# Block transposes that read every second of 64 columns, in two instructions a tile, with eight DMAs a chunk

### What does this kernel compute?

```python
xn = _layernorm(x, axis=-1)
# attention
qkv = jnp.einsum('bsd,od->bso', x, w_qkv)          # q, k get rotary embedding
logits = jnp.einsum('bqhd,bkhd->bhqk', q, k) * scale
attn = jax.nn.softmax(logits.astype(jnp.float32), axis=-1)
out = jnp.einsum('bhqk,bkhd->bqhd', attn, v)
return jnp.einsum('bso,do->bsd', out.reshape(B, S, H * D), w_out)
# whole layer
x = x + attention(xn, w_qkv, w_out) + ffn(xn, up_kernel, up_bias, down_kernel, down_bias)
```

### What was edited?

Before, one transpose turns the 1024 columns of a tile: for each block of 128 keys it takes every fourth key, 32 of them, four times (`b` from 0 to 3). After, each 128 keys are two halves of 64, and a transpose turns one half of each of them, every second key, 32 of them, twice. Two instructions make a tile, and a DMA moves 64 partitions of `keys_first` instead of 128.

```diff
-CHUNK_MOVES = QUADS
+CHUNK_MOVES = 2 * QUADS
...
                 for a in range(QUADS):
-                    sp.dma_start(keys_first[:, slot, a].rearrange("p j x -> p (j x)"),
-                                 turned_blocks[a * QUAD:(a + 1) * QUAD, slot].rearrange("p b j t q -> p b (j t q)")
-                                 ).then_inc(keys_moved[n % 4], 16)
+                    for half in range(2):
+                        sp.dma_start(keys_first[half * (P // 2):(half + 1) * (P // 2), slot, a].rearrange("p j x -> p (j x)"),
+                                     turned_blocks[a * QUAD:(a + 1) * QUAD, slot, 2 * half:2 * half + 2].rearrange(
+                                         "p b j t q -> p b (j t q)")).then_inc(keys_moved[n % 4], 16)
...
                 dve.wait_ge(probs_ready, (i * 16 + k) * 2 + n + 1)
-                nc.vector.transpose(turned_blocks[:, k % 2, :, :, n, :].rearrange("p b j q -> p j b q"),
-                                    probs[:, (2 * k + n) % 4, :].rearrange("p (j q b) -> p j b q", b=QUADS, q=QUAD)
-                                    ).then_inc(blocks_turned, 1)
+                for half in range(2):
+                    keys = probs[:, (2 * k + n) % 4, :].rearrange("p (j h q b) -> p h j b q", h=2, q=QUAD, b=2)[:, half]
+                    last = nc.vector.transpose(turned_blocks[:, k % 2, 2 * half:2 * half + 2, :, n, :].rearrange("p b j q -> p j b q"), keys)
+                last.then_inc(blocks_turned, 1)
```

### What did one profiled run look like?

The page is one execution under the profiler, slowest core; times in us unless marked ns, Lnnn a source line. Parts: engine busy times, 40 slices in busy tenths (PEclk is TensorE's granted clock), DMA queues, the critical chain, the costliest instruction groups (busy, mean ns, idle before and its releaser), DMA issues. The chain is left out here.

```text
span 2730.8 us, 40497 instructions
## 1 busy us (share of the span) xinstructions
PE 2531.5 (93%) x12656; PEld 2175.5 (80%) x12656; DVE 2368.9 (87%) x2697; ACT 1350.1 (49%) x2518; POOL 1836.3 (67%) x1480
## 2 busy tenths in 40 slices
PE   5998999999899999989999998999999899999899
PEld 4887878878787888878788787878878787887688
DVE  7989889898988989898898989889898988989866
ACT  5544544545454455445445454544545454554333
POOL 6677767767776776777677677767767776776222
PEclk9999999999999999999999999999999999999999
DMA  3555545546654555556555554646555455554651
GB/s 104 125 131 120 132 110 134 127 116 168 150 132 110 136 130 120 129 120 162 136 138 127 116 137 111 138 112 165 135 138 136 112 132 119 130 124 103 163 196 62
DMA packets 217340, 354.16 MB, mean 130 GB/s; under 512 B 21456, under 2 KB 79056, under 8 KB 217040
## 3 DMA queue, kind: packets, MB, share of 16 engines
q1 hardware_dynamic: 217296, 353.66, 53.9%
HBM read 66.26 MB, written 18.87 MB: 31 GB/s over the span
## 5 line engine op out<-in xcount | busy, mean ns | idle before, releaser
L687 DVE STREAM_TRANSPOSE turned_blocks<-probs 128x1024 f32<-128x1024 f32 x512 | 1013.8, 2021 | 25.3 <-DVE mx_inv L776 9.9
L905 PE MATMUL o_ps<-keys_first,v_rows 128*128 128x256 f32 x4096 | 979.6, 394 | 0.0
L581 ACT ACTIVATE probs<-s_ps,neg_max 128x1024 f32<-128x1024 f32 x512 | 571.4, 1116 | 802.3 <-DVE neg_max L679 797.5
L905 PEld LDWEIGHTS o_ps<-keys_first,v_rows 128*128 128x128 f32 x4096 | 803.4, 200 | 114.9 <-DMA keys_first<-turned_blocks 0.2
L905 PE MATMUL s_ps<-seq_parts 128*128 128x512 f32 x3072 | 829.5, 407 | 13.9 <-ACT probs L581 11.1
L679 DVE TENSOR_REDUCE neg_max<-s_ps 128x1 f32<-128x1024 f32 x512 | 617.6, 1221 | 227.0 <-PE s_ps L905 227.0
L459 POOL TENSOR_TENSOR rope_a<-rope_a,cos 128x512 f32<-128x512 f32 x253 | 327.6, 1295 | 610.0 <-ACT rope_b L573 609.9
L905 PEld LDWEIGHTS s_ps<-seq_parts 128*128 128x128 f32 x3072 | 575.9, 188 | 133.4 <-ACT probs L581 12.0
L905 PE MATMUL slot_ps<-seq_parts,w_parts 128*128 128x512 f32 x1512 | 387.9, 392 | 1.6 <-ACT probs L573 1.6
L464 POOL TENSOR_TENSOR rope_a<-rope_a,rope_b 128x512 f32<-128x512 f32 x253 | 331.3, 1309 | 19.8
L466 POOL TENSOR_TENSOR seq_parts<-rope_a,seq_parts 128x512 fp32r<-128x512 f32 x253 | 328.1, 1297 | 19.8
(11 more groups left out here) (109 smaller groups left out, 2135.9 us busy)
## 6 DMA issues: line engine op xcount, KB each, us to landing
keys_first<-turned_blocks SPq DMA_DIRECT2D x1024, 256.0 KB, 4.6
w_raw<-in_w_qkv SPq DMA_DIRECT2D x96, 256.0 KB, 4.1
seq_parts<-xnt_parts SPq DMA_DIRECT2D x14, 1024.0 KB, 9.3
wo_raw<-in_w_out SPq DMA_DIRECT2D x64, 128.0 KB, 3.4
y<-in_x SPq DMA_DIRECT2D x16, 256.0 KB, 4.3
ln_x<-in_x SPq DMA_DIRECT2D x16, 256.0 KB, 3.9
xnt_parts<-ln_hi SPq DMA_DIRECT2D x16, 256.0 KB, 4.1
xnt_parts<-ln_lo SPq DMA_DIRECT2D x16, 256.0 KB, 3.9
```

The lines of the kernel that those rows point to most:

```text
L581: nc.scalar.activation(probs[:, k2 % 4, :], s_ps[k2 % 2][:, :], ACT.Exp, bias=neg_max[:, col:col + 1], accum_out=row_sum[:, col:col + 1]). ...
L687: nc.vector.transpose(turned_blocks[:, k % 2, :, :, n, :].rearrange("p b j q -> p j b q"), probs[:, (2 * k + n) % 4, :].rearrange("p (j q ...
L905: ins = nc.tensor.matmul(out, w, m, start=(n == 0), stop=(n == len(terms) - 1))
```

### What were the times without the change?

| | |
|---|---|
| median of 3 runs | 2743.87 us (2742.72 to 2746.14) |
| profiled execution: its time, its span | 2732.64 us, 2730.8 us |
| TensorE busy | 2531.5 us (93%) |
| VectorE busy | 2368.9 us (87%) |
| GpSimd busy | 1836.3 us (67%) |
| ScalarE busy | 1350.1 us (49%) |
| mean granted TensorE clock | 0.969 |
| DMAs of the blocks to `keys_first` | 1024 of 256 KB, 613 ns each on the issuing queue, 4.6 us to landing (medians) |
| all DMA queues | 354.16 MB in 217340 packets, 53.9% of 16 engines |

### What was expected?

In attention TensorE and VectorE were taken to limit the kernel in turns. Shorter waits (76 us) and a fuller clock (32 us) sum to 108 us, less 2 for new frictions, giving 2638 us, between 2585 and 2710.

### Did it help?

The kernel now needs 3.3% less time.

| | before | after |
|---|---|---|
| median | 2743.3 us (4 runs) | 2651.25 us (2650.27 to 2651.99, 4 runs) |
| ratio to before | | 0.9667 (95% interval 0.965 to 0.9684) |
| profiled span | 2730.8 us | 2648.5 us |
| TensorE busy | 2531.5 us | 2489.9 us |
| TensorE not busy (span less busy) | 199.3 us | 158.6 us |

The kernel is 92 us faster by the medians. The two profiled spans differ by 82.3 us, since the profiled execution of the kernel before, at 2732.64 us, was faster than all four that stand behind its median. These 82.3 us split evenly: TensorE has 40.7 us less without work, and its unchanged 12656 matmuls are busy for 41.6 us less.

A forecast was written before the change was run, and what follows sets the result against it.

The forecast's parts named there:

- The wide step is what makes the transpose slow.: VectorE's transposes in attention: reads 8 instead of 16 bytes apart give back 0.8 us a tile, 1.6 a step.
- its way to a slower kernel: VectorE's float32 transpose costs two cycles a column whatever its step; about 2757 us; chance of slower 0.15.
- TensorE's wait for `o_lo`: TensorE in attention, around LayerNorm: the waits for `o_lo`, 79.2 us in all, go.
- TensorE's wait for `ln_xn`: TensorE at LayerNorm: the 65.7 us wait mostly stays; gives back 1.6 us less the part moving over from `o_lo`.
- Next to nothing new stands in the way.: Whole kernel: new frictions cost 2 us, taken off the 108 us sum.
- TensorE waits 76 us less.: TensorE's waits for `o_lo` and `ln_xn` in 16 rounds: some 4.7 of 9 us a round come back, 76 us.
- The fuller clock gives 32 us.: TensorE, with fewer gaps, keeps its full clock longer: about 2 us a round, 32 us.
- The total.: Whole kernel: a sum of 108 us, less 2 for new frictions, giving 2638 us.
- Eight DMAs a chunk fit before the matmuls that read them.: Moves to `keys_first`: eight issue in about 4.9 us at 613 ns each, within about 15 us before the matmuls.

### Why was the prediction right, and where it missed?

The prediction was 2638 us (2585 to 2710), faster; the measured time was 2651.25 us, a ratio of 0.9667 (0.965 to 0.9684). The main cause of the gain is the distance between the float32 columns that VectorE's transpose reads. With one instruction a tile and four moves a chunk as before, but reads 8 bytes apart instead of 16, the transpose fell from 2021 to 1230 ns and the kernel took 2652.94 us, ratio 0.9677; with adjacent columns read, and nothing else changed, it was 1230 ns again and 2650.31 us, ratio 0.9666. Two instructions a tile with reads still 16 bytes apart made the kernel about 1% longer (2773.33 us, ratio 1.0106), and eight moves alone changed nothing (2740.65 us, ratio 1.0001).

- *The wide step is what makes the transpose slow.* Right. The split of the duration was off: from instructions of 512 and 1024 columns the narrow read costs (1230 - 670) / 512 = 1.09 ns a column and the wide one (2021 - 1073) / 512 = 1.85 ns, a factor of 1.7 and not 2, and each instruction has 110 to 125 ns beside its columns. So a tile in two instructions took 1.36 us where 1.2 us was predicted, and a second instruction costs about twice the 60 ns that the prediction gave it in its way to a slower kernel. The CAST that served as the model (0.93 ns a column) was no measure of it. The Trainium skill (SBUF — State Buffer, Specifications) asks for two hits in each 16-byte line for full bandwidth; the traces agree on which side each step falls: 4 and 8 bytes both gave 1230 ns, 16 bytes 2021.
- *TensorE's wait for `o_lo` (the low part of the attention output, which VectorE computes behind its transposes) goes.* Right: of 79.2 us of TensorE's time, 0.1 us was left in attention, since `o_lo` now stands behind 2.7 us of transposes a step and no longer behind 4 us.
- *TensorE's wait for `ln_xn` (LayerNorm's output, at the end of a chain of small VectorE operations) stays mostly but gives some back.* This step failed. It rose from 65.7 to 83.8 us. VectorE did come to the chain earlier: it starts 0.9 us before TensorE runs out of work, against 0.05 us in the kernel before. But the chain then ran beside all five rotary operations of GpSimd instead of three, and took 6.4 instead of 4.4 us. Three of its four two-column operations lasted 1.1 to 1.2 us, each ending with a GpSimd operation, and both products for `ln_xn` 1.4 us, where 0.16 and 0.41 us are the times with GpSimd idle. With the rotary work of that moment cut to 16 of 512 columns the wait was 10.4 us, and with the same work held back until `ln_xn` was written it was 9.9 us and the kernel took 2598.79 us. The Trainium skill (SBUF — State Buffer, Terms) describes a port pair that VectorE and GpSimd hold in turn for a whole instruction; the traces fit that for these operations, while the transposes, from 656 to 716 ns, and the maxima, from 1181 to 1226 ns, show no sign of it.
- *Next to nothing new stands in the way.* This was sized too small, 2 us. TensorE now gets to the scores of a new head before GpSimd has the rotated queries or keys: 25.4 us, 1.7 us a round, where it was 0.9 us in all.
- *TensorE waits 76 us less.* This is the term that was sized too large. These waits took 145 us before and 109 us after, 36 us less in attention; over the whole span TensorE's idle time fell by 41 us. The 76 us are already less than the 79.2 of the wait for `o_lo` alone, so the sum let the wait for `ln_xn` grow by some 3 us, although the words promised a gain there; it grew by 18.1 us, and the new wait took 24.5 us more.
- *The fuller clock gives 32 us.* The size was about right. Before, there were two stretches a round in which the granted clock fell below 2.4 GHz, one behind the wait for `o_lo` (0.83 in the mean of 10 us) and one behind LayerNorm (0.66). The first is gone, the second stays at 0.68. By the mean granted clocks the loss went from (1 - 0.969) x 2730.8 = 85 us to (1 - 0.979) x 2648.5 = 56 us, an estimate of 29 us. TensorE's busy time for the same matmuls fell by 41.6 us; where the other 13 us come from no run shows.
- *The total.* That it came within 14 us is in part luck. The waits gave 33 us less than forecast. About 10 us of that came back in the busy time, more than the forecast gave the clock, and another 10 us lie between the two medians but not between the two profiled spans.
- *Eight DMAs a chunk fit before the matmuls that read them.* Right: 601 ns each on the issuing queue, 2.7 us to landing, and no wait of TensorE for `keys_first` in the list of waits.

VectorE was relieved of 321 us of busy time and the kernel of 92. The rest was never on the path: in an ordinary step TensorE already worked without a gap, and VectorE's time there turned into its own waiting, for the scores (222 to 333 us) and for ScalarE's `o_hi` (2 to 124 us).

### What carries over to other kernels?

Look at the distance in bytes between neighbouring elements of a slow VectorE read, and not only at its count: for this float32 transpose, 8 bytes instead of 16 was worth more than the second instruction cost, and 4 brought nothing more. Other operations and types were not measured. Price the gain by the waits that end at that engine, and then ask which engine it will newly run beside; here the same small operations lasted seven times as long beside GpSimd. If an engine's short chain is what others wait for, try holding back the neighbour's long operations for that moment: a single wait on GpSimd took the kernel from a ratio of 0.9667 to 0.951, though 39.4 us of waiting came back elsewhere.

### What did the runs show of the hardware that was not expected?

- A float32 transpose of 1024 columns takes 1230 ns with reads 4 or 8 bytes apart and 2021 ns with reads 16 bytes apart; one of 512 columns takes 670 ns with reads 8 bytes apart and 1073 ns with reads 16 bytes apart.
- A VectorE operation on two columns of a float32 tensor in SBUF lasted 0.15 to 0.17 us with GpSimd held back and up to 1.19 us while GpSimd worked on 512 columns, ending about 0.02 us behind GpSimd's operation. The transposes of 512 columns kept to 656 to 716 ns, in a kernel where GpSimd is busy for 69% of the span.
- Twice as many DMAs of half the size, 128 instead of 256 KB, landed in 3.1 instead of 4.6 us each (2.7 us in the kernel after, where each reads 32 partitions instead of 16); the kernel's time didn't change (ratio 1.0001).
